# Four transposes of a vision and mixture-of-experts kernel moved from TensorE to VectorE and DMAs

**Trace summary.** How to read it: one execution, slowest core, us unless ns; L and a number is a source line. 1 busy time by engine, 2 the same in 40 slices (tenths; PEclk the granted TensorE clock), 3 DMA queues, 4 the chain that set the end, 5 groups by cost and what they waited for, 6 DMA issues and landing times.

```text
span 599.5 us, 10953 instructions
## 1 busy us (share of the span) xinstructions
PE 576.8 (96%) x3204; PEld 295.8 (49%) x3204; DVE 428.6 (71%) x1370; ACT 338.8 (57%) x943; POOL 399.6 (67%) x393
## 2 busy tenths in 40 slices
PE   5589999999999999999999999999999999999996
PEld 4465354545536454553645555364554535444453
DVE  5868979494977949497694949769494976747363
ACT  2465455647566564756656485664638566565461
POOL 2439567693958769495876948587594857768471
PEclk9999999999999999999999999999999999999999
DMA  6000000101001010100101000010100000000000
GB/s 214 19 19 1 1 1 2 36 1 36 1 2 36 1 37 1 34 3 2 36 1 36 1 28 10 2 37 1 36 2 19 1 2 19 1 19 1 18 2 35
DMA packets 6091, 11.24 MB, mean 19 GB/s; under 512 B 1041, under 2 KB 1682, under 8 KB 5906
## 3 DMA queue, kind: packets, MB, share of 16 engines
q1 hardware_dynamic: 5570, 10.24, 5.1%
q10 hardware_dynamic: 432, 0.32, 0.2%
q0 software_dynamic: 32, 0.00, 0.0%
HBM read 6.37 MB, written 4.19 MB: 18 GB/s over the span
## 4 chain that ended last, share of the span: by engine, by line
PE 87%; DVE 2%; issue 2%; POOL 1%; ACT 0%; POOLq 0%; ACTq 0%; DVEq 0%
PE ps L1140 35%; PE py L1153 33%; PE ps L1099 3%; PE ps L1054 2%; PE ps L1077 2%; PE py L1160 2%; PE ps L1109 2%; PE ps L1034 2%; PE ps L1175 1%; PE py L1175 1%; PE ps L1201 1%; PE ps L1090 1%; POOL hg L412 1%; PE ps L1045 1%; PE ps L1067 0%
## 5 line engine op out<-in xcount | busy, mean ns | idle before, releaser
L412 POOL TENSOR_TENSOR hg<-rl,gt 128x512 f32<-128x512 f32 x192 | 237.0, 1276 | 50.1 <-ACT rl L572 50.1
L841 DVE SCALAR_TENSOR_TENSOR hg<-ps,nb,gt 128x512 f32<-128x512 f32 x320 | 220.9, 744 | 30.6 <-PE ps L1140 22.9
L1140 PE MATMUL ps<-xs,w1f 64*128 64x512 f32 x1024 | 225.5, 593 | 0.4 <-ACT rl L572 0.2
L1153 PE MATMUL py<-hg,w2s 128*64 128x512 f32 x960 | 211.8, 594 | 0.0
L572 ACT ACTIVATE rl<-ps,b1s 128x512 f32<-128x512 f32 x192 | 131.7, 687 | 89.5 <-PE ps L1140 89.0
L1140 PEld LDWEIGHTS ps<-xs,w1f 64*128 64x128 f32 x1024 | 106.0, 187 | 108.0 <-issue 100.2
L1153 PEld LDWEIGHTS py<-hg,w2s 128*64 128x64 f32 x960 | 67.3, 137 | 131.1 <-issue 131.1
L686 DVE TENSOR_TENSOR hin<-ps,posb 128x512 f32<-128x512 f32 x16 | 11.0, 687 | 89.3 <-PE ps L1034 89.3
L473 ACT ACTIVATE sq<-hc 128x512 f32<-128x512 f32 x16 | 10.1, 631 | 86.1 <-DVE hc L707 86.1
L398 POOL TENSOR_TENSOR yg<-yn,vectors_sb 128x512 f32<-128x512 f32 x15 | 19.1, 1271 | 47.0 <-ACT yn L562 47.0
L517 ACT ACTIVATE xn<-h,shift,rstd 128x64 f32<-128x64 f32 x128 | 44.1, 427 | 2.9 <-POOL shift L386 1.5
(11 more groups left out here) (117 smaller groups left out, 654.1 us busy)
## 6 DMA issues: line engine op xcount, KB each, us to landing
xin<-in_patches SPq DMA_DIRECT2D x16, 256.0 KB, 2.6
out<-res SPq DMA_DIRECT2D x15, 256.0 KB, 2.0
w1f<-in_w SPq DMA_DIRECT2D x1, 1024.0 KB, 7.5
w2f<-in_w SPq DMA_DIRECT2D x1, 512.0 KB, 4.0
posb<-in_pos SPq DMA_DIRECT2D x1, 256.0 KB, 3.9
out<-end_res SPq DMA_DIRECT2D x2, 128.0 KB, 1.7
fixed_sb<-in_fixed ACTq DMA_DIRECT2D x1, 140.0 KB
vectors_sb<-in_vectors ACTq DMA_DIRECT2D x1, 104.0 KB, 3.4
```

Of the source, the lines that this page charges most:

```text
L412: nc.gpsimd.tensor_tensor(hg[g % GRING][:, :], rl[n % RRING][:, :], gt[par][:, tile_of(q)], ALU.mult).then_inc(gated_pool, 1)
L841: nc.vector.scalar_tensor_tensor(hg[g % GRING][:, :], ps[bank_of(g)][:, :], nb1[:, c:c + 1], gt[par][:, tile_of(q)], ALU.max, ALU.mult).th ...
L1140: nc.tensor.matmul(ps[bank_of(g)][:, :], w1f[rows, c * P:(c + 1) * P], xs[par][rows, :], start=True, stop=True).then_inc(s_done, 1)
L1153: last = nc.tensor.matmul(py[tile * C:(tile + 1) * C, :], w2s[:, c * C:(c + 1) * C], hg[(g + tile) % GRING][:, :], start=c == 0, stop=c == ...
```

**Timings so far.**

- time, median of 3: 602.15 us
- time of the profiled execution: 601.81 us
- span of the profile: 599.5 us
- TensorE busy: 576.8 us, 96%
- VectorE busy: 428.6 us, 71%
- GpSimd busy: 399.6 us, 67%
- ScalarE busy: 338.8 us, 57%
- TensorE's granted clock: full from 0 to 590 us
- DMA traffic: 11.24 MB in 6,091 packets, mean 19 GB/s

**Task.**

```python
h = einsum(patches, W) + b + pos_embed                      # 16 x 1024 x 64
t = layernorm(h)
k, v = ln_per_head(t, ...), ln_per_head(t, ...)             # 8 heads of 8 channels
h = h + (t @ (k.T @ v / N) per head) + t
x = layernorm(h)
logits = x @ gate_w + gate_b                                # 16 experts
topk_w = softmax(top 2 of logits)
hid = relu(einsum("bsh,ehf->bsef", x, w1) + b1)             # every expert, 128 hidden units
moe = sum over the top 2 of topk_w * (hid @ w2 + b2)
h = h + layernorm(x + moe) * gamma + beta
```

**Modification.** In the steps, VectorE turns each 32x32 block of the gates, the centred tokens, x and the second layer's output in place (the last one straight from PSUM). A DMA in four parts writes the turned pieces to their places in a buffer in device memory, in runs of 32 floats; further DMAs read the buffer back whole. The gates are read eight times, once for each group of 16 partitions. The hidden units are ordered by unit and then expert now, so w1, w2, b1 and b2 are laid out anew on the host or by their load. TensorE's transposes, and ScalarE's copies for them, are left for the first images, which the prologue makes, and for the last image's output. Orders on VectorE, GpSimd, ScalarE and TensorE change with it. In the prologue TensorE gets 52 more matmuls of 128x128 whose results nobody reads.

```diff
+            def gates_to_memory(k):
+                sp.wait_ge(gates32_ready, k)
+                wait(sp, gates_in, UN * 16 * (k - 1))
+                for a in range(P // 32):
+                    sp.dma_start(gates_turned[:, 32 * a:32 * (a + 1)].rearrange("(b i) j -> i b j", i=32),
+                                 gates32[32 * a:32 * (a + 1), :].rearrange("i (b j) -> i b j", j=32)
+                                 ).then_inc(gates_out, 16)
+            def gates_from_memory(k, par):
+                sp.wait_ge(gates_out, P // 32 * 16 * k)
+                wait(sp, y_pairs, CHUNKS * (k - 1))
+                for u in range(UN):
+                    sp.dma_start(gt[par][u * NE:(u + 1) * NE, :],
+                                 gates_turned.rearrange("(e t) j -> e (t j)", t=T)).then_inc(gates_in, 16)
+            def rows_to_memory(mem, pieces, out_sem):
+                for a in range(P // 32):
+                    sp.dma_start(mem.rearrange("(r i) (j a q) -> a i j r q", i=32, a=4, q=32)[a],
+                                 pieces[32 * a:32 * (a + 1), :].rearrange("i (j r q) -> i j r q", r=4, q=32)
+                                 ).then_inc(out_sem, 16)
+            def tokens_to_memory(k):
+                sp.wait_ge(ht32_ready, k - 2)
+                wait(sp, ht_in, 16 * (k - 3))
+                rows_to_memory(tokens_mem, ht32, ht_out)
+            def tokens_from_memory(k):
+                sp.wait_ge(ht_out, P // 32 * 16 * (k - 2))
+                sp.wait_ge(attended, k)
+                sp.dma_start(ht[:, :], tokens_mem[:, :]).then_inc(ht_in, 16)
...
             def step(s, par):
                 if has(s + 4):
                     load(s + 4, par)
+                if has(s + 1):
+                    gates_to_memory(s + 1)
+                if has(s + 3):
+                    tokens_to_memory(s + 3)
+                if has(s + 1):
+                    gates_from_memory(s + 1, 1 - par)
+                if has(s + 3):
+                    tokens_from_memory(s + 3)
+                if has(s + 2):
+                    x_to_memory(s + 2)
+                if has(s + 1):
+                    y_to_memory(s)
+                if has(s + 2):
+                    x_from_memory(s + 2, par)
+                if has(s + 1):
+                    y_from_memory(s)
                 if has(s - 1):
                     store(s - 1)
...
+            def turn_tokens_32(k):
+                dve.wait_ge(hcen_ready, k + 1)
+                wait(dve, ht_out, P // 32 * 16 * (k - 3))
+                nc.vector.transpose(ht32[:, :], hcen[:, :]).then_inc(ht32_ready, 1)
+            def turn_y_32(k):
+                dve.wait_ge(y_pairs, CHUNKS * (k + 1))
+                wait(dve, y_out, P // 32 * 16 * k)
+                nc.vector.transpose(y32[:, :], py[:, :]).then_inc(y32_ready, 1)
+            def turn_gates_32(k):
+                dve.wait_ge(gates_ready, k + 1)
+                wait(dve, gates_out, P // 32 * 16 * (k - 1))
+                nc.vector.transpose(gates32[:, :], gates[:, :]).then_inc(gates32_ready, 1)
...
+            def keep_busy(n):
+                for _ in range(n):
+                    nc.tensor.matmul(ps[0][:, 0:P], wt[:, :], wt[:, :], start=True, stop=True)
...
                         gate_logits(s + 1, 1 - par)
                     if has(s + 2):
                         attention(s + 2)
-                if has(s - 1):
-                    tokens_again(s - 1)
                 if has(s) and has(s + 1):
                     for c in range(CHUNKS):
                         combine(s, par, c)
                 if has(s + 3):
                     gram(s + 3)
-                if has(s + 1):
-                    turn_gates(s + 1, 0)
-                    turn_gates(s + 1, 1)
-                if has(s + 3):
-                    turn_tokens(s + 3)
                     times_v(s + 3)
-                if has(s + 2):
-                    turn_x(s + 2)
                 if has(s + 4):
                     embed_patches(s + 4, par)
```

More of the change, by code:

```diff
@@ L78, in has, with tower @@
     return 0 <= batch < B
-def tower(nc, patches, tok_w, pos, vectors, kv_weight, kv_bias, per_row, w1, w2, b2, fixed, out):
+def tower(nc, patches, tok_w, pos, vectors, kv_weight, kv_bias, per_row, w1, w2, b2, fixed, gates_turned,
+          tokens_mem, x_mem, y_mem, out):
     with ExitStack() as ctx:
@@ L144, in tower @@
         ht = sb("ht", [P, W])
+        ht32 = sb("ht32", [P, T * C])
+        x32 = sb("x32", [P, T * C])
+        y32 = sb("y32", [P, W])
+        f = sb("f", [P, T * C])
         maug = sb("maug", [C + 1, C + 1])
@@ L174, in tower @@
         gates = sb("gates", [P, T * NE])
+        gates32 = sb("gates32", [P, T * NE])
         spread = sb("spread", [P, N])
@@ L238, in tower @@
         g_turned, g_copied = sem("g_turned"), sem("g_copied")
+        gates32_ready, gates_out, gates_in = (sem(x) for x in ("gates32_ready", "gates_out", "gates_in"))
         s_done, relu_done = sem("s_done"), sem("relu_done")
         gated_dve, gated_pool = sem("gated_dve"), sem("gated_pool")
-        y_pairs, y_copied, f_done = (sem(x) for x in ("y_pairs", "y_copied", "f_done"))
+        y_pairs = sem("y_pairs")
+        ht32_ready, x32_ready, y32_ready = (sem(x) for x in ("ht32_ready", "x32_ready", "y32_ready"))
+        ht_out, x_out, y_out, ht_in, x_in, f_in = (
+            sem(x) for x in ("ht_out", "x_out", "y_out", "ht_in", "x_in", "f_in"))
         yc_ready, ss3_ready, std3_ready = (sem(x) for x in ("yc_ready", "ss3_ready", "std3_ready"))
@@ new lines, in tokens_to_memory, with x_to_memory @@
+            def tokens_to_memory(k):
[6 more added lines that the diff above has]
+                sp.dma_start(ht[:, :], tokens_mem[:, :]).then_inc(ht_in, 16)
+            def x_to_memory(k):
+                sp.wait_ge(x32_ready, k - 1)
+                wait(sp, x_in, 16 * (k - 2))
+                rows_to_memory(x_mem, x32, x_out)
@@ new lines, in x_from_memory, with y_to_memory @@
+            def x_from_memory(k, par):
+                sp.wait_ge(x_out, P // 32 * 16 * (k - 1))
+                sp.wait_ge(s_done, STEP * (k - 1))
+                sp.dma_start(xs[par][:, :], x_mem[:, :]).then_inc(x_in, 16)
+            def y_to_memory(k):
+                sp.wait_ge(y32_ready, k + 1)
+                wait(sp, f_in, 16 * k)
+                for r in range(P // 32):
+                    sp.dma_start(y_mem.rearrange("(a q) (j r i) -> r q j a i", q=32, r=4, i=32)[r],
+                                 y32[32 * r:32 * (r + 1), :].rearrange("q (j a i) -> q j a i", a=4, i=32)
+                                 ).then_inc(y_out, 16)
@@ L306, in _, with y_from_memory @@
+            def y_from_memory(k):
+                sp.wait_ge(y_out, P // 32 * 16 * (k + 1))
+                wait(sp, yc_ready, k)
+                sp.dma_start(f[:, :], y_mem[:, :]).then_inc(f_in, 16)
             load(0, 0)
@@ L340, in _ @@
             pool.wait_ge(zero_ready, 2)
-            pool.dma_start(b2f[0:P:UN, :], b2[:, :]).then_inc(b2_in, 16)
+            pool.dma_start(b2f[0:NE, :], b2[:, :]).then_inc(b2_in, 16)
             def center_tokens(k):
                 pool.wait_ge(mean1_ready, k + 1)
-                wait(pool, ht_turned, k)
+                if k <= 3:
+                    wait(pool, ht_turned, k)
+                else:
+                    pool.wait_ge(ht32_ready, k - 3)
                 wait(pool, sqt_ready, k)
@@ L371, in weigh_experts @@
                 pool.wait_ge(hits_ready, k + 1)
-                wait(pool, spread_ready, k)
+                if k == 1:
+                    pool.wait_ge(spread_ready, 1)
+                wait(pool, gates32_ready, k - 1)
                 nc.gpsimd.tensor_tensor(wt2[:, :], egap[:, :], wt1[:, :], ALU.mult).then_inc(wt2_ready, 1)
@@ L379, in weigh_experts, with by_place @@
                 pool.wait_ge(gats_ready, 2 * k + 2)
-                nc.gpsimd.tensor_tensor(gates[:, :], gat1[:, :], gat2[:, :], ALU.add).then_inc(gates_ready, 1)
+                def by_place(buf):
+                    return buf[:, :].rearrange("p (j n e) -> p j n e", n=TILES, e=NE)
+                nc.gpsimd.tensor_tensor(gates[:, :].rearrange("p (e n j) -> p j n e", n=TILES, j=TT),
+                                        by_place(gat1), by_place(gat2), ALU.add).then_inc(gates_ready, 1)
             def shift_again(k):
@@ L410, in gate_chunk @@
                 wait(pool, y_pairs, (g - GRING) // 2 + 1)
-                pool.wait_ge(g_copied, 2 * s + 2)
+                if s == 0:
+                    pool.wait_ge(g_copied, 2)
+                else:
+                    pool.wait_ge(gates_in, UN * 16 * s)
                 nc.gpsimd.tensor_tensor(hg[g % GRING][:, :], rl[n % RRING][:, :], gt[par][:, tile_of(q)],
@@ L443, in step @@
                     add_attention(s + 2)
-                if has(s + 3):
-                    center_tokens(s + 3)
                 if has(s + 1):
@@ L448, in step @@
                     gate_sum(s + 1)
+                    weigh_experts(s + 1)
```

(124 more changed lines are left out.)

6 lines of the change are left out of this document (removed).

**After the run.** Run time went down by 3.2%.

The kernel after the change takes 583.56 us (median of 4 runs, 583.13 to 584.13) against 602.24 us for the kernel before in the same session. The ratio is 0.9684, with a 95% interval of 0.9661 to 0.9707: 18.7 us less. The profiled execution took 584.13 us, its span is 582.3 us.

What follows compares the result with a forecast made beforehand. TensorE, busy 576.8 of 599.5 us, was taken as the bound. Removing 32.1 us of transposes and giving back 5 leaves 27 us, so 575 us; 2 us for stalls made 577 us, range 569 to 603.

Steps and rivals of the forecast that it cites:

- The removed work: 20 TensorE transposes leaving each batch, sized by their weight loads, were to take away 32.1 us in all.
- the 0.4 us: Given back per batch for the Gram matrix's copy, no longer hidden before the product with V, and hand-overs; 5 us in all.
- 2 us were set aside for stalls on memory: Added to the sum for stalls here and there, since the gates' write and read back just about fit before the first gating.
- TensorE was taken to stay the limit: In each batch, TensorE work that leaves shortens the batch, as long as nothing new makes it wait.
- VectorE's operations were priced alone: VectorE's four new turns per batch were put at about 0.7 us or less each, within 9 us of room.
- The feared way to a slower kernel: Batch DMAs: 6,656 pieces at 88 ns take 37 us a batch, kernel about 625 us; chance of slower overall 0.23.
- the 40 ns of the estimate: Perhaps the cost of each small DMA piece, giving 17 us of a 33 us batch.
- The fillers: The prologue's extra matmuls were counted as nothing, because the clock was taken as granted in full already.

**Why the prediction was right, and where its sum was off.**

**The main cause.** The time fell from 602.2 to 583.6 us because 20 transposes a batch left TensorE, which never idled before. With 20 dummy transposes put back at the old places, and all new DMAs and VectorE's turns kept, the kernel took 599.6 us and its batch 35.12 us, as before the change. So 16 of the 18.7 us are that work, less what the change gave back. The remaining 2.2 us are the rest; by the spans (1.5 us) half of it lies in the prologue.

**The removed work was sized right, what it buys was not.** The forecast was 577 us: 2.2 us of transposes leave a batch and 0.4 us come back, because the product with V now waits for a copy of the Gram matrix. So a batch was to gain 1.8 us. It gained 0.98 (35.12 to 34.14), and the step that failed is the 0.4 us. By the starts in the two timelines the transposes had taken 2.1 us of a batch, close to the forecast, and 1.1 us came back. Of it 0.94 us is TensorE's wait for the copy, in each of 13 batches, since ScalarE is still busy with the eight scalings of the last normalisation when the Gram matrix is done. I had priced the copy (0.2 us) and the hand-overs and not asked where ScalarE would be at that time. The direction and its cause, TensorE's removed work, held. The number, 6.6 us too low, is closer than its steps were. Over the twelve middle batches the gain was 12.2 us where about 22 had been forecast. Against that the prologue gave 1.35 us that the sum had at nothing, and 2 us were set aside for stalls on memory that did not come. One first layer of the changed kernel ran at half clock for 3.4 us and cost 1.7 us more; its cause is open.

**Behind the wait a new chain sets the batch.** TensorE was taken to stay the limit as long as it stayed busy. It is still 95% busy, but eight dummy transposes put in the gap, 0.88 us a batch, left the time at 583.3 us. Taking the copy ahead of three of the scalings did not help either (583.1 us): by the trace the batch was then held over GpSimd and VectorE. Leaving out one VectorE turn of 0.70 us did: 576.7 us, with the batch at 33.59 us. Read from the trace, the chain goes from the end of the first layer over the gate logits to VectorE, through the experts' choice, the centring, the turn of the tokens, the statistics and the sums, then over ScalarE's roots and its two normalisations to the copy and to GpSimd, and over the product with V and the embedding back to the first layer. The change moved the gates' work and the turns ahead of the statistics on VectorE: ScalarE's first normalisation began 7.8 us after the second layer's start before (270.26 to 278.02), and begins 12.0 us after it now (261.84 to 273.85).

**VectorE's operations were priced alone.** The turns took what was estimated, 0.67 to 0.71 us for 128x512 and 0.31 for the gates. Three old operations grew, because in the new order they run beside GpSimd's. From 150 to 420 us, the kernel before:

```profile
L707 DVE TENSOR_TENSOR hc<-hin,hmean 128x512 f32<-128x512 f32 x8 | 5.4, 678 | 0.0
L804 DVE TENSOR_TENSOR gap<-top 128x8 f32<-128x8 f32 x8 | 4.0, 502 | 0.3
L759 DVE TENSOR_TENSOR am<-am,fixed_sb 128x128 f32<-128x128 f32 x7 | 2.0, 291 | 0.2
```

and the same of the kernel after:

```profile
L787 DVE TENSOR_TENSOR hc<-hin,hmean 128x512 f32<-128x512 f32 x8 | 10.2, 1272 | 0.0
L884 DVE TENSOR_TENSOR gap<-top 128x8 f32<-128x8 f32 x8 | 8.7, 1088 | 0.3
L839 DVE TENSOR_TENSOR am<-am,fixed_sb 128x128 f32<-128x128 f32 x8 | 3.5, 439 | 0.3
```

That is 1.3 us more a batch for the same work (a fourth, L696, took 0.31 us less, since it no longer runs beside a long one of GpSimd's), and the centring of the heads (L787) lies on the chain. The subtraction L884, of eight numbers in a partition, took 0.17 us in the prologue before (at 33.84 us), 0.50 in a batch before and takes 1.09 now, so most of that is not computing. All three read two operands from SBUF. The Trainium skill says in "SBUF — State Buffer", in its section "SBUF: two separate sides", that VectorE with two SBUF inputs and a GpSimd operation that reads SBUF take a shared port pair in turn, each for its whole instruction. The timeline agrees: the subtraction began at 263.28, while an addition of GpSimd's ran from 263.07 to 264.34, and ended at 264.36. How much of the missing time such collisions cost was not isolated by any run. With the turn of the tokens moved behind the statistics, and the gates' reads issued ahead of the tokens' writes, the kernel gained only 4.2 us (579.4 us), half of the expected gain: the addition ahead of the first gating, 439 ns long in the changed kernel, then took 1,365 ns beside GpSimd's.

**Memory held.** The feared way to a slower kernel was that 6,656 small pieces a batch cost 88 ns each. The queue's packets took 25.5 ns on average, large ones included, below even the 40 ns of the estimate. SyncE issued the gates' last read by 277.17 us, such a read lands 2.3 us after its issue, and VectorE gates from 281.28 on. That leaves about 1.8 us. TensorE's only waits for DMAs are for loads at the start, 4.1 us for the embedding's weights above all, as before the change (4.1 us); VectorE, ScalarE and GpSimd wait for none of the new ones. The 2 us set aside for stalls were not needed for them.

**The fillers were not worth nothing.** The 52 matmuls of the prologue whose results nobody reads were to gain nothing. I read a granted clock of 1.00 for the prologue before and counted nothing. Yet eight matmuls of 128x128 took 2.08 us there and take 1.16 with the fillers: the trace has no record of the clock before 36.8 us, and the 1.00 stood for nothing there. Without the fillers the changed kernel took 585.2 us, its clock was recorded as 0.50, which is 1.2 GHz, from 20 to 30 us, where TensorE was busy 3.5 of 10 us, and the first layer started 1.9 us later. With them TensorE is busy 8.5 of 10 us there and the clock is 1.00. The Trainium skill says in "TensorE: Matmul & The Clock Gate", Part 1, that the clock is held back by default and activity releases it; these two windows agree. The time is less firm than the mechanism: 1.6 us between medians whose intervals overlap. A gain in the prologue made up for a small part of what the batches lacked.

**What to carry to other kernels.**

When work leaves the engine that never idles, follow the chain that is left and ask of each engine on it where it will be when its turn comes; the gain ends where the next chain begins, here after 1.0 of the 2.1 us that left each batch. A copy of 0.2 us costs a wait of 0.9 if its engine has just begun eight other operations, and moving the copy alone doesn't help if these feed another engine. Put new work on VectorE behind what others wait for, and look which GpSimd operation it will then run beside.

**What the hardware showed that was not expected.**

- A clock shown as full can be a clock that was not recorded. The view of the kernel before shows 1.00 from 20 to 30 us, but the trace's first record lies at 36.8 us, and until then its matmuls took nearly twice as long as the same ones later (2.08 and 1.14 us). Compare the durations of equal matmuls before a term is set to zero.
- The granted clock can fall to half in the middle of a run: in the changed kernel for 3.4 us from 485.4 us on, which cost 1.7 us. When two kernels differ by a few us, look whether one has such a stretch.
- VectorE operations with two SBUF operands took 0.15 to 1.1 us longer beside GpSimd's (291 to 1,365 ns for the same 128x128 addition, in the kernel before and with the turn moved). The turns, with one operand, kept to 0.66 to 0.72 us for 128x512. One operand is no safeguard: the scaling L696 of 128x64 took 636 ns before, beside GpSimd's addition L354 (271.39 to 272.03, and 270.70 to 271.97), and takes 329 ns now.
- Runs of 128 bytes were cheap enough here: 112,802 packets at 25.5 ns on average, a DMA share of 0.37 in a batch, and 2.2 us from issue to landing for the tokens' writes of 64 KB.
